# Two more waits for TensorE in GpSimd's stream of embedding gathers

## The edit

GpSimd gets two more waits in each batch. Batch i, counted through all tiles, is issued only after TensorE has finished the norm products (L319) of batch i-2; and the second half of its gathers only after TensorE has finished the gram matrices (L352) of chunk i-8, which stand at the end of the same quarter. Waits for counts of zero or less are left out, so the first acts from the third batch, the second from the ninth.

```diff
                 for b in range(4):
                     after(pool, nrm_ready, 2 * (t - 2) + b // 2 + 1)
+
+                    after(pool, gw_done, 4 * t + b - 1)
                     for f in features(b):
+                        if f == features(b)[len(features(b)) // 2]:
+                            after(pool, gram_done, 4 * t + b - 1 - PROJECT)
                         pool.indirect_dma_start(out=emb[t % 2][:, f, :], out_offset=None, in_=tables[f],
                                                 in_offset=bass.IndirectOffsetOnAxis(ap=idx[:, t, f:f + 1], axis=0)
                                                 ).then_inc(gathered[t % 2][b], 16)
```

## What the kernel has to compute

```python
e = jnp.stack([tbl_0[ids[:, 0]], ..., tbl_25[ids[:, 25]]], axis=1)   # (2048, 26, 64)
x = layer_norm(dense_t @ Wd.T, gd, bd)
y = layer_norm(jnp.einsum('bnd,ed->bne', e, Ws), gs, bs)
y = layer_norm(jnp.einsum('bne,pn->bep', y, Wsi), gsi, bsi)
T = jnp.concatenate([x[:, None, :], jnp.swapaxes(y, 1, 2)], axis=1)  # (2048, 33, 128)
Z = jnp.einsum('bnd,bmd->bnm', T, T)
z = layer_norm(Z[:, TRIL_I, TRIL_J] @ Wl.T, gl, bl) * mask            # 384 of 512 kept
h = jnp.maximum(jnp.concatenate([z, dense_t], axis=1) @ W_top1 + b_top1, 0.0)
h = jnp.maximum(h @ W_top2 + b_top2, 0.0)
out = h @ W_top3
```

## Baseline

| | before |
|---|---|
| median of 3 runs | 669.04 us (668.19 to 670.7) |
| profiled execution: time, span | 669.09 us, 667.3 us |
| TensorE busy (matmul) | 532.6 us, 80% |
| VectorE busy | 524.3 us, 79% |
| GpSimd busy | 440.8 us, 66% |
| ScalarE busy | 275.4 us, 41% |
| chain that ended last | VectorE 38%, issue 31%, TensorE 16%, ScalarE 12%, gathers' DMA and others 3% or less |
| granted TensorE clock | 0.951 of full speed |

### Profiler output for the unedited kernel

How to read it: one execution, slowest core, us unless ns; L and a number is a source line. 1 busy time by engine, 2 the same in 40 slices (tenths; PEclk the granted TensorE clock), 3 DMA queues, 4 the chain that set the end, 5 groups by cost and what they waited for, 6 DMA issues and landing times.

```text
span 667.3 us, 17199 instructions
## 1 busy us (share of the span) xinstructions
PE 532.6 (80%) x6955; PEld 402.4 (60%) x6955; DVE 524.3 (79%) x769; ACT 275.4 (41%) x666; POOL 440.8 (66%) x422
## 2 busy tenths in 40 slices
PE   1645756887888988889798889888888888988986
PEld 1544544555565757576676667666667575756666
DVE  3697888888888898888897988888888888886610
ACT  0411323444353535453535445453435453534422
POOL 6777777777777777777777777777777777100000
PEclk9999689778998999999999989999898999898999
DMA  7211111111111111111111111111111111000000
GB/s 196 74 22 33 25 27 31 27 32 27 34 25 33 27 32 26 36 25 28 32 26 34 26 33 28 33 26 35 25 33 26 26 25 29 8 1 2 3 1 0
DMA packets 22606, 20.19 MB, mean 30 GB/s; under 512 B 12016, under 2 KB 14720, under 8 KB 22528
## 3 DMA queue, kind: packets, MB, share of 16 engines
q0 software_dynamic: 13312, 13.66, 11.3%
q1 hardware_dynamic: 8400, 4.33, 2.5%
q10 hardware_dynamic: 816, 1.11, 0.5%
HBM read 19.07 MB, written 0.01 MB: 29 GB/s over the span
## 4 chain that ended last, share of the span: by engine, by line
DVE 38%; issue 31%; PE 16%; ACT 12%; SPq 2%; DMA 1%; DVEq 1%; ACTq 0%
DVE yb L781 9%; ACT sq L508 7%; DVE byn L776 5%; PE b_l L416 5%; DVE prod L747 4%; DVE nrm L767 4%; PE b_y L340 3%; DVE var_n L751 2%; PE b_mix L328 2%; DVE rstd_y L793 2%; SPq L208 2%; DVE zb L806 1%; DVE st_o L827 1%; PE b_a L319 1%; PE b_l L394 1%
## 5 line engine op out<-in xcount | busy, mean ns | idle before, releaser
L253 POOL DMA_INDIRECT emb<-in_tbl,idx x416 | 440.1, 1058 | 128.6 <-issue 126.5
L508 ACT ACTIVATE sq<-yb 128x1024 f32<-128x1024 f32 x64 | 67.7, 1057 | 263.1 <-DVE yb L781 238.4
L788 DVE TENSOR_REDUCE var_y<-sq 128x32 f32<-128x1024 f32 x64 | 78.1, 1220 | 71.9 <-ACT sq L508 69.7
L340 PE MATMUL b_y<-mixed,projw 64*128 64x512 f32 x256 | 78.5, 693 | 31.6 <-ACT mixed L503 31.4
L319 PE MATMUL b_a<-gram_w,embt 128*128 128x128 f32 x416 | 68.9, 310 | 19.7 <-ACT embt L492 19.3
L796 DVE TENSOR_TENSOR V<-yb,rstd_y 128x1024 f32<-128x1024 f32 x64 | 78.5, 1226 | 2.2
L781 DVE TENSOR_TENSOR yb<-b_y,bias_y 128x1024 f32<-128x1024 f32 x64 | 77.8, 1215 | 2.9 <-PE b_y L340 2.8
L319 PEld LDWEIGHTS b_a<-gram_w,embt 128*128 128x128 f32 x416 | 58.9, 215 | 27.9 <-ACT embt L492 26.6
L328 PE MATMUL b_mix<-mix,byn 128*128 128x128 f32 x512 | 74.5, 293 | 0.0
L394 PE MATMUL b_l<-wlt,zt 128*128 128x512 f32 x160 | 72.9, 603 | 0.5 <-ACT zt L555 0.5
L328 PEld LDWEIGHTS b_mix<-mix,byn 128*128 128x128 f32 x512 | 68.6, 208 | 0.2
(11 more groups left out here) (131 smaller groups left out, 698.5 us busy)
## 6 DMA issues: line engine op xcount, KB each, us to landing
emb<-in_tbl,idx POOLq DMA_INDIRECT x416, 2.5
dense<-in_r_dense_t SPq DMA_DIRECT2D x16, 128.0 KB, 2.0
V<-in_L_rec_Wl ACTq DMA_DIRECT2D x1, 1056.0 KB, 5.4
w<-in_W_top SPq DMA_DIRECT2D x2, 512.0 KB, 7.1
w<-in_W_top SPq DMA_DIRECT2D x1, 768.0 KB
out_y<-y_sb SPq DMA_DIRECT2D x16, 0.5 KB
idx<-in_ids SPq DMA_DIRECT2D x1, 195.0 KB, 5.1
wd<-in_L_rec_Wd SPq DMA_DIRECT2D x1, 128.0 KB, 4.3
```

The lines of the kernel that those rows point to most:

```text
L253: pool.indirect_dma_start(out=emb[t % 2][:, f, :], out_offset=None, in_=tables[f], in_offset=bass.IndirectOffsetOnAxis(ap=idx[:, t, f:f + ...
L340: last = nc.tensor.matmul(b_y[:, j2, :], projw[r, :], mixed[c % 2][r, :], start=True, stop=True, tile_position=(64 * j2, 0))
L508: nc.scalar.activation(sq[:, :, :, :], yb[c % 2][:, :, :, :], ACT.Square, scale=NP ** -0.5).then_inc(y_squared, 1)
L788: nc.vector.tensor_reduce(var_y[c % 2][:, :], sq[:, :, :, :].rearrange("e h s p -> e (h s) p"), AXX, ALU.add).then_inc(vary_done, 1)
```

## A guess before measuring

VectorE was taken to set the pace, with GpSimd hardly faster and losing part of its lead. About 2 us at the start plus 2 us over 14 tiles made 4 us: 673 us, range 668 to 685 us, slower 0.52.

## Timing with the edit

Run time went up by 1.1%.

The change made the kernel slower: 677.11 us, the median of 10 runs (675.45 to 681.76), against 669.87 us for the kernel before on the same chips (667.96 to 673.65). The ratio is 1.011 (95% interval 1.008 to 1.014), 7.2 us. The kernel grew by four lines: L314 is what L310 was, and the gathers are now L257.

The account below looks back on a forecast made before the run.

Parts of the forecast that it names:

- VectorE sets the pace, GpSimd is hardly faster: Where the change acts: VectorE sets the pace; GpSimd gathers without pause, 1.367 us each, 35.5 us for a 26-gather tile.
- The start: a batch 2.7 us late, of which 2 us reach VectorE: Second tile's first batch: held by the third batch's norms wait, it lands at 54.1 us, against transposes at 51.39 us.
- The steady part: the first batch of a tile comes 1.6 us late: After a wait mid-fourth batch until 536.93 us, the next lands at 554.5 us, against transposes at 552.82 us.
- A tenth of that is lost, 2 us over 14 tiles: Steady part: VectorE has its own transposes in that quarter, so only 0.15 us a tile counts as lost.
- GpSimd stops waiting once it is late: Steady part: the reason given for holding it unlikely that each late batch shows in full, 25 us on top.

## Looking back

### Why the prediction was right in direction and short in size

The main cause: the wait in the middle of a batch takes away the lead by which GpSimd's gathers landed ahead of their use, and the first batch of a tile, with eight gathers instead of six, then lands late on TensorE. Alone this wait costs 5.1 us (674.86 us against 669.73 us); the wait ahead of a batch costs 2.5 us (672.2 us), and 2.2 us of that is there when only the third batch of the whole run waits (671.97 us). The two sum to 7.6 us, and the whole change cost 7.2 us. With both waits looking one batch further back the time is that of before (669.95 us), so it is the lost lead that costs, not the wait instructions, of which that kernel has 116 more than before.

The forecast was 673 us, 4 us slower, made of 2 us at the start and 2 us in the steady part; 677.11 us lies in its range of 668 to 685 us.

- *VectorE sets the pace, GpSimd is hardly faster.* Right. A gather costs GpSimd 1.37 us, so a tile of 26 takes 35.5 us. That is the kernel's own pace: before the change the first batches of the 15th and 16th tile were transposed at 518.38 and 552.82 us, 34.4 us apart, and those of the 14th and 15th at 482.92 and 518.38 us, 35.5 us apart. Before the change the last gather of such a batch ended, from the fourth tile on, 5.8 to 8.3 us ahead of its transposes, of which landing took about 1.5 us (the page's 2.5 us count from a gather's start and so hold its own 0.94 us). There was a lead, but hardly any spare speed to win it back.
- *The start: a batch 2.7 us late, of which 2 us reach VectorE.* Right in size, in part by errors that cancel. In the changed kernel the second tile's first batch was transposed at 54.76 us instead of 51.39 us, 3.4 us late, and the first wait alone cost 2.2 us in time. The sum added 2.5 us of landing to the end of the last gather and so counted that gather's 0.94 us twice; but the 20 gathers took 28.3 us (24.84 to 53.17 us) instead of 27.3 us, and began half a microsecond later than reckoned.
- *The steady part: the first batch of a tile comes 1.6 us late.* The path was right, and the size about right with some luck: with the gather's 0.94 us counted once the same sum gives 0.7 us. In the profiled execution of the changed kernel the first batches of the sixth to the 16th tile were late by 0 to 3.35 us, 2.0 us on average (21.95 us over 11 tiles).
- *A tenth of that is lost, 2 us over 14 tiles.* This is the term that was mis-sized: it measured 5.1 us. In the trace of the kernel with the middle wait alone (an execution of 678.1 us, the slowest of six), TensorE waited 15.1 us for first batches, and VectorE fell behind the kernel before by 6.3 us between the fifth tile's first batch (1.5 us behind) and the last batch of all (7.8 us behind): about four tenths. The forecast looked at VectorE's own transposes, which do cover the quarter in which the batch is late (VectorE was busy for 4.01 us of the 4.05 us from 277.95 us on). It didn't follow the delay into the next quarter, where ScalarE copies TensorE's late results before it takes the square root that VectorE needs. With the middle wait alone VectorE waited 7.1 us for these square roots, against 1.6 us before the change; that is 5.5 us of the 9.0 us by which the traced execution was longer. With the wait ahead of a batch alone, and with the first wait alone, it was 1.6 us as before.
- *GpSimd stops waiting once it is late.* Wrong, and it is how the loss can come back. A late first batch makes that quarter's gram matrices late too, and the batch two further on waits for these in its middle. In the profiled execution of the changed kernel the first batch transposed at 277.95 us was 3.35 us late, and the middle of the batch two later waited 1.84 us for the gram matrices of that very quarter; in three more tiles, with a first batch 2.59 to 3.04 us late, the same wait was 0.86 to 2.24 us. VectorE meanwhile had lost 2 us (its product for the late batch began 5.7 us later than before the change, that for the next one 7.8 us), so the gathers were ahead again and could be held again.

A part of the late batch's price is TensorE's clock. In the changed kernel it was granted 1.00 in the stretch from 268.80 to 277.90 us, which ended in the idle time of 3.35 us, and 0.58 from 277.95 to 282.00 us, between its two levels of 1.2 and 2.4 GHz (0.50 and 1.00). The same work before the change ran at 1.00. TensorE's clock was below 0.7 in the same way after five of the ten late first batches, and at 1.00 after the other five. In this one, from the first transposes to the start of the projection it took 4.01 us instead of 3.01 us (277.95 to 281.96 us against 268.81 to 271.82 us), so 1 us came on top of a delay of 3.35 us, and VectorE lost about 2 us of the sum. What the clock adds to the 5.1 us as a whole was not measured apart.

What stays open: that the delay crosses to VectorE through ScalarE's order is read from the traces and was not tried by another order on ScalarE; nor was it tried which of a tile's four middle waits costs most. The traced execution of the changed kernel was 14 us longer than that of the kernel before, where the medians are 7.2 us apart; why single executions differ that much is open.

### What to carry to other kernels

An engine that feeds another at nearly the same pace lives on its lead. Here the waits that cut the first batches' lead down to about what the landing takes cost time, and the same waits one batch further back, which left the lead as it was, cost nothing that shows. Before adding a wait, compare per batch the end of the last transfer with its first use, in the largest batch, not on average; and look from which event a landing time is counted before adding it to a sum. When a late transfer is priced, follow it through the in-order queues of the engines behind it into the next stage, and look whether what it delays is the very event that the wait is for.

### What the hardware showed

A gather on GpSimd is lengthened by some of VectorE's work. Undisturbed it takes 0.94 us, but 80 of the 416 in the kernel before took over 1.15 us, and in all of these VectorE had ended a product of two tensors in SBUF 0.7 to 0.8 us before the gather ended (L796 or L767 in 77, a product of the preparation in the other three). A gather that had begun before such a product took 0.95 us as ever, unless an earlier product had held it. In the kernel before, GpSimd's gather at 318.71 us and VectorE's product under it:

```profile
318.71 1.81 POOL L253 DMA_INDIRECT emb<-in_tbl,idx  x1 [0.30 <-issue]
320.83 0.95 POOL L253 DMA_INDIRECT emb<-in_tbl,idx  x1 [0.30 <-issue]
```

```profile
318.48 1.23 DVE L796 TENSOR_TENSOR V<-yb,rstd_y 128x1024 f32<-128x1024 f32 x1
```

The product ended at 319.71 us and the gather at 320.52 us. VectorE isn't seen to pay for it: the product took 1.23 us, the mean of all 64 is 1226 ns, and the eight that run after the last gather took 1.23 us too. Over all gathers the time above 0.944 us sums to 48 us of GpSimd's 440.1 us. The Trainium skill (SBUF — State Buffer, "SBUF: two separate sides") says that VectorE and GpSimd share one pair of ports under an exclusive lock, taken also by a VectorE operation with two SBUF inputs against a GpSimd operation that reads SBUF; the trace agrees, since only products of two tensors in SBUF lengthen a gather, and under the bias addition from PSUM (L781) alone a gather took 0.95 us at most.
